# Turning two row groups for the mixture's router inside cross-attention's last half-steps, and splitting the last tiles after the router

### What does this kernel compute?

```python
x = x + self_attention(layernorm(x), ...)
x = x + cross_attention(layernorm(x), ctx, pos, ...)
h = layernorm(x).reshape(2048, 256)
logits = h @ router_w.T                                  # 16 experts
top_vals, top_idx = jax.lax.top_k(softmax(logits), 4)    # then scaled to sum 1
routed = sum over the 4 experts e: comb[:, e] * ((silu(h @ w_gate[e]) * (h @ w_up[e])) @ w_down[e])
shared = (silu(h @ sh_gate) * (h @ sh_up)) @ sh_down     # 704 wide
x = x + routed + sigmoid(h @ sh_gate_w) * shared
```

### What was edited?

- Groups 0 and 1 are turned by TensorE (4 transposes at a time, in place of some of the `busy` matmuls) in half-steps 30 to 33 of cross-attention and copied by ScalarE into a new tile `m_turned`; the buffer of group 0 is then free and group 2 is normalised in half-steps 32 and 33.
- In the mixture the head starts with the transposes of group 2. The transposes of group 3 go to other PSUM banks (`s2[:, 1]`), the logits have two banks and two copies in SBUF, and the steps are ordered so that the logits of one group are made before those of the group ahead are turned back.
- ScalarE's splits of the shared weights are spread otherwise between these steps.
- The high and low parts of groups 2 and 3 are made later: on ScalarE behind the first shared unit, on VectorE between the choice of the experts and the use of the rank sums. The low parts of groups 0 and 1 stay ahead of the router.

```diff
@@ cross_attention, tensor(pe, c)
             if c > DRAIN:
-                busy(nc, g, s1[:, 1, :], 5 if c < NH else 3)
+                busy(nc, g, s1[:, 1, :], 3 if c < NH else 1)
+                g["ahead"]["turn"](pe, c - TURNS_AT)
...
             if c > DRAIN:
-                busy(nc, g, s1[:, 1, :], 2 if c < NH else 4)
+                g["ahead"]["turn"](pe, c - TURNS_AT)
+                busy(nc, g, s1[:, 1, :], 0 if c < NH else 2)
@@ rows_ahead
+    def turn(pe, half):
+        n, a = half // 2, half % 2
+        pe.wait_ge(g["xn_done"], n + 1)
+        pe.wait_ge(g["cross"]["mT_out"], NB)
+        if half:
+            pe.wait_ge(g["x_full"], half)
+        for i in range(2):
+            for k in range(KC):
+                last = nc.tensor.transpose(g["s1"][:, 0, D * i + P * k:D * i + P * k + P], xn[:, n % 2, 2 * a + i, P * k:P * k + P], g["ident"][:])
+        last.then_inc(g["trx_done"], 1)
+
+    def keep(act, half):
+        n, a = half // 2, half % 2
+        act.wait_ge(g["trx_done"], half + 1)
+        src = g["s1"][:, 0, :].rearrange("p (i k t) -> p i k t", i=2, k=KC)
+        nc.scalar.copy(g["turned"][:, n, :, 2 * P * a:2 * P * a + 2 * P].rearrange("p k (i t) -> p i k t", i=2), src).then_inc(g["x_full"], 1)
...
@@ rows_ahead, vector(dve, c)
+        if TURNS_AT + 2 <= c < TURNS_AT + 4:
+            if c == TURNS_AT + 2:
+                dve.wait_ge(g["trx_done"], 2)
+                dve.wait_ge(g["xn_stored"][0], 16)
+            for i in range(2):
+                normalised(dve, 2 * BT + 2 * (c - TURNS_AT - 2) + i)
@@ mixture, scalar
+            split_hi(0)
+            split_hi(1)
+            logits_out(0)
+            turned_out(2)
+            logits_out(1)
+            split_hi(2)
+            turned_out(3)
+            logits_out(2)
+            split_hi(3)
+            split_hi(4)
+            logits_out(3)
+            split_hi(5)
+            def late_parts(n):
+                act.wait_ge(w_lo, NCH)
+                act.wait_ge(x_full, 2 * n + 2)
+                nc.scalar.copy(xhi[n], xf[n]).then_inc(late_hi, 1)
...
-            for u in range(EARLY):
+            unit_out(0)
+            for n in range(ET, NT):
+                late_parts(n)
+            for u in range(1, EARLY):
                 unit_out(u)
@@ mixture, vector
-            last_rows(2)
-            parts(0)
-            last_rows(3)
-            for n in range(1, NR):
-                parts(n)
+            dve.wait_ge(trx_done, 4)
+            dve.wait_ge(xn_stored[1], 16)
+            for b in range(NB - BT, NB):
+                ahead["normalised"](dve, b)
+            for n in range(ET):
+                lower_parts(n)
...
             nc.vector.tensor_copy(slot_no[:], slot_no_i[:])
+            for n in range(ET, NT):
+                lower_parts(n)
             dve.wait_ge(ranks_done, 1)
@@ mixture, tensor
-            transposes(0)
-            for n in range(NR):
-                (logits of n; transposes(n + 1); logits of n turned back)
+            transposes(2)
+            logits(0)
+            transposes(3)
+            logits(1)
+            turn_logits(0)
+            logits(2)
+            turn_logits(1)
+            logits(3)
+            turn_logits(2)
+            turn_logits(3)
@@ hidden(u)
                 pe.wait_ge(x_full, 2 * NR)
+                pe.wait_ge(lgT_out, NR)
                 pe.wait_ge(x_lo, t + 1)
```

More of the change, by code:

```diff
@@ L55 @@
 SHARE_AT = 4
-MOMENTS_AT, ROWS_AT, FETCH_AT = 12, 20, 4
+MOMENTS_AT, ROWS_AT, FETCH_AT, TURNS_AT = 12, 20, 4, 30
 FREQ1 = 10000.0 ** -0.5
@@ L646, in cross_attention @@
     DRAIN = NH - 3
-    g["cross"] = {"init": init, "zeroed": zeroed, "mx": mx, "qk": qk, "v": v, "xcT_done": xcT_done, "x_added": x_added, "steps": (FIRST, LAST)}
+    g["cross"] = {"init": init, "zeroed": zeroed, "mx": mx, "qk": qk, "v": v, "xcT_done": xcT_done, "x_added": x_added, "mT_out": mT_out, "steps": (FIRST, LAST)}
     def half(h):
@@ L957, in normalised, with scalar @@
             last.then_inc(g["xn_done"], 1)
+    def turn(pe, half):
[13 more added lines that the diff above has]
+        nc.scalar.copy(g["turned"][:, n, :, 2 * P * a:2 * P * a + 2 * P].rearrange("p k (i t) -> p i k t", i=2), src).then_inc(g["x_full"], 1)
+    def scalar(act, c):
+        if TURNS_AT <= c < TURNS_AT + 2 * ET:
+            keep(act, c - TURNS_AT)
     def store(sp, n):
@@ L989, in sync @@
                 store(sp, n)
-    return {"normalised": normalised, "store": store, "vector": vector, "gpsimd": gpsimd, "sync": sync}
+    return {"normalised": normalised, "store": store, "vector": vector, "gpsimd": gpsimd, "sync": sync, "scalar": scalar, "turn": turn}
 def attention(nc, io, g, tmp):
@@ L1057, in _ @@
                 step(act, 3, t)
+                rows["scalar"](act, t - BEHIND)
                 if t == -4:
@@ L1087, in mixture @@
     sd = sb("sd", [P, NCH, D])
-    stage = sb("stage", [P, 3584])
+    stage = sb("stage", [P, 3432])
     sg = sb("silu_gate", [P, 2, TT])
@@ L1092, in mixture @@
     xn = g["rows"]
-    xf = [stage[:, KC * TT * (n % 2):KC * TT * (n % 2 + 1)].rearrange("p (k t) -> p k t", k=KC) for n in range(NR)]
-    lgT = stage[0:NE + 1, 2 * KC * TT:2 * KC * TT + TT]
+    xf = [g["turned"][:, n] if n < ET else stage[:, KC * TT * (n - ET):KC * TT * (n - ET + 1)].rearrange("p (k t) -> p k t", k=KC) for n in range(NR)]
+    lgT = [stage[0:NE + 1, 2048 + TT * a:2048 + TT * a + TT] for a in range(2)]
+    turned_ps = {2: s1, 3: s2[:, 1]}
     hot = stage[:].bitcast(BF16)
@@ L1111, in mixture @@
     slot = sb("slot", [P, NB, NE])
-    pick = sb("pick", [P, NB, NE])
+    pick = lg
     counts = sb("counts", [P, NE])
@@ L1160, in mixture @@
     xn_done, xn_stored = g["xn_done"], g["xn_stored"]
-    (trx_done, x_full, x_hi, late_hi, x_lo, lgT_done, lgT_out, logit_done) = (sem("m_" + n) for n in (
-        "trx_done", "x_full", "x_hi", "late_hi", "x_lo", "lgT_done", "lgT_out", "logit_done"))
+    trx_done, x_full = g["trx_done"], g["x_full"]
+    (x_hi, late_hi, x_lo, lgT_done, lgT_out, logit_done) = (sem("m_" + n) for n in (
+        "x_hi", "late_hi", "x_lo", "lgT_done", "lgT_out", "logit_done"))
     top_logit = sem("top_logit")
@@ L1290, in split_hi, with turned_out, logits_out @@
                 nc.scalar.copy(gate_up(0, q, n), raw_gu[:, :, :, P * q:P * q + n]).then_inc(w_hi, 1)
-            for n in range(NR):
-                if n >= 2:
-                    act.wait_ge(x_lo, n - 1)
+            def turned_out(n):
                 for a in range(2):
                     act.wait_ge(trx_done, 2 * n + a + 1)
-                    src = s1[:, a, :].rearrange("p (i k t) -> p i k t", i=2, k=KC)
+                    src = turned_ps[n][:, a, :].rearrange("p (i k t) -> p i k t", i=2, k=KC)
                     nc.scalar.copy(xf[n][:, :, 2 * P * a:2 * P * a + 2 * P].rearrange("p k (i t) -> p i k t", i=2), src).then_inc(x_full, 1)
-                if n < 2:
-                    for q in range(3 * n, 3 * n + 3):
-                        split_hi(q)
+            def logits_out(n):
                 act.wait_ge(lgT_done, n + 1)
[L1303 to L1308, removed]
+                need(act, logit_done, n - 1)
+                nc.scalar.copy(lgT[n % 2], s2[0:NE + 1, 0, n % 2, :]).then_inc(lgT_out, 1)
+            split_hi(0)
[14 more added lines that the diff above has]
+                nc.scalar.copy(xhi[n], xf[n]).then_inc(late_hi, 1)
             def unit_out(u):
@@ L1351, in _, with lower_parts @@
             nc.vector.memset(pr[:, :, NE:NE + 4], -1.0).then_inc(r_dve, 1)
[L1353 to L1360, removed]
+            dve.wait_ge(trx_done, 4)
+            dve.wait_ge(xn_stored[1], 16)
+            for b in range(NB - BT, NB):
+                ahead["normalised"](dve, b)
+            def lower_parts(n):
                 if n < ET:
+                    dve.wait_ge(x_full, 2 * n + 2)
                     nc.vector.tensor_copy(xhi[n], xf[n]).then_inc(x_hi, 1)
@@ L1511, in transposes @@
                 pe.wait_ge(xn_done, n + 1)
-                need(pe, x_full, 2 * n)
+                pe.wait_ge(x_full, 2 * ET)
                 for a in range(2):
@@ L1515, in transposes, with logits, turn_logits @@
                         for k in range(KC):
-                            last = nc.tensor.transpose(s1[:, a, D * i + P * k:D * i + P * k + P], xn[:, n % 2, 2 * a + i, P * k:P * k + P], ident[:])
+                            last = nc.tensor.transpose(turned_ps[n][:, a, D * i + P * k:D * i + P * k + P], xn[:, n % 2, 2 * a + i, P * k:P * k + P], ident[:])
                     last.then_inc(trx_done, 1)
-            transposes(0)
-            for n in range(NR):
+            def logits(n):
                 pe.wait_ge(x_full, 2 * n + 2)
-                need(pe, lgT_out, n)
+                need(pe, lgT_out, n - 1)
                 for k in range(KC):
-                    last = nc.tensor.matmul(s2[0:NE + 1, 0, 0, :], g["wr"][:, k, :], xf[n][:, k, :], start=(k == 0), stop=(k == KC - 1))
```

(12 more changed lines are left out.)

### What did one profiled run look like?

One profiled execution on the slowest core, in us unless ns is written; L12 is line 12 of the kernel. 1 busy time (PEld: TensorE's weight loads), 2 busy tenths in 40 slices (PEclk: granted clock), 3 DMA queues, 4 the chain that ended last, 5 costly groups with the idle time before them and its releaser, 6 DMA issues. The chain is left out here.

```text
span 714.0 us, 18522 instructions
## 1 busy us (share of the span) xinstructions
PE 669.6 (94%) x6914; PEld 508.0 (71%) x6929; DVE 379.3 (53%) x816; ACT 284.6 (40%) x640; POOL 324.6 (45%) x421
## 2 busy tenths in 40 slices
PE   4899999978999999999887999899999999999997
PEld 3767777645787878787753788577777777777885
DVE  3556553435566667776526799452222222222778
ACT  1465555431445454544435422133343333333321
POOL 2367644343222222321006222677777777775332
PEclk9999999999999999999998999999999999999999
DMA  7000000001142111112103980223333333332961
GB/s 216 14 15 10 11 11 13 15 14 31 30 108 38 27 34 29 34 29 60 37 2 103 272 211 1 59 97 104 104 104 104 104 104 104 102 101 88 335 211 44
DMA packets 49558, 55.87 MB, mean 78 GB/s; under 512 B 8463, under 2 KB 43777, under 8 KB 49473
## 3 DMA queue, kind: packets, MB, share of 16 engines
q1 hardware_dynamic: 39124, 33.16, 17.3%
q0 software_dynamic: 7584, 20.72, 8.6%
q10 hardware_dynamic: 2764, 0.80, 0.5%
HBM read 34.34 MB, written 14.55 MB: 68 GB/s over the span
## 5 line engine op out<-in xcount | busy, mean ns | idle before, releaser
L1630 PE MATMUL s<-wx,routed_out 128*128 x316 | 107.8, 464 | 0.5 <-issue 0.5
L1478 DVE TENSOR_TENSOR routed_out<-s,routed_out 128x176 f32<-128x176 f32 x79 | 27.0, 342 | 140.7 <-ACT routed_out L1338 140.6
L753 ACT ACTIVATE b_pt<-s 128x1024 f32<-128x1024 f32 x64 | 63.5, 1020 | 75.1 <-PE s L807 75.1
L1277 POOL DMA_INDIRECT slot_rows<-stage,dest x79 | 78.0, 987 | 27.5 <-issue 18.6
L1250 POOL DMA_INDIRECT routed_in<-normed_rows,token x79 | 77.2, 977 | 24.0 <-issue 20.3
L1649 PE MATMUL last<-wx,routed_out 88*128 x316 | 81.4, 380 | 0.6 <-DVE routed_out L1483 0.6
L735 DVE TENSOR_REDUCE b_mx<-s 128x8 f32<-128x1024 f32 x32 | 39.2, 1225 | 58.6 <-PE s L854 58.6
L1258 POOL TENSOR_TENSOR h_full<-h_full,silu_gate 128x512 f32<-128x512 f32 (+1 forms) x24 | 33.0, 1376 | 80.1 <-ACT h_full L1319 80.1
L1630 PEld LDWEIGHTS s<-wx,routed_out 128*128 128x128 f32 x316 | 54.4, 192 | 18.1 <-issue 1.7
L1649 PEld LDWEIGHTS last<-wx,routed_out 88*128 88x128 f32 x316 | 53.7, 190 | 5.4 <-issue 1.1
L1344 ACT COPY stage<-last 128x256 f32<-128x256 f32 x79 | 29.4, 372 | 61.3 <-PE last L1649 61.3
(11 more groups left out here) (273 smaller groups left out, 1392.7 us busy)
## 6 DMA issues: line engine op xcount, KB each, us to landing
wx<-slot_rows SPq DMA_DIRECT2D x16, 512.0 KB, 7.9
b_qk<-b_rot SPq DMA_DIRECT2D x128, 32.0 KB
wx<-in_w_gate SPq DMA_DIRECT2D x4, 528.0 KB
wx<-in_w_up SPq DMA_DIRECT2D x4, 528.0 KB
wx<-in_w_down SPq DMA_DIRECT2D x4, 528.0 KB
x_sb<-in_x SPq DMA_DIRECT2D x4, 512.0 KB, 6.0
normed_rows<-m_rows SPq DMA_DIRECT2D x4, 512.0 KB, 4.0
out<-x_sb SPq DMA_DIRECT2D x16, 128.0 KB, 3.1
```

The source lines that it names most:

```text
L753: nc.scalar.activation(pt[:, c % 2, u].rearrange("p h q -> p (h q)"), s2[:, u].rearrange("p a n -> p (a n)"), ACT.Exp, scale=HD_B ** -0.5) ...
L1277: nc.gpsimd.indirect_dma_start(out=slot_rows[:, :], out_offset=bass.IndirectOffsetOnAxis(ap=dest[:, n:n + 1].bitcast(U32), axis=0), in_=ys ...
L1630: last = nc.tensor.matmul(s2[:, n % 2, 0, 0:2 * FE], xT[:, n % 2, P * k:P * k + P], wx[:, bass.ds(e, 1), 2 * FE * k:2 * FE * k + 2 * FE].r ...
```

### What were the times without the change?

| | before |
|---|---|
| time, median of 3 (lowest to highest) | 714.08 us (713.95 to 715.39) |
| the profiled execution's own time | 715.75 us |
| its span | 714.0 us |
| TensorE matmul busy | 669.6 us, 94% |
| VectorE busy | 379.3 us, 53% |
| ScalarE busy | 284.6 us, 40% |
| GpSimd busy | 324.6 us, 45% |
| mean granted TensorE clock | 0.992 |

### Did it help?

The kernel now needs 0.79% less time.

| | before | after |
|---|---|---|
| median (lowest to highest), 20 runs each | 716.01 us (713.50 to 727.23) | 711.92 us (707.75 to 722.29) |
| ratio after / before | | 0.9921 (0.9898 to 0.9943) |
| the profiled execution's own time, its span | 715.75, 714.0 us | 708.37, 706.6 us |
| TensorE matmul busy | 669.6 us | 666.4 us |
| mean granted TensorE clock, profiled execution | 0.992 | 0.997 |

Some executions of either kernel run some ten microseconds longer at a lower mean granted clock (0.971 to 0.978 after); the medians contain them, the ratio leaves them out. Of the 714.08 us of the first three runs the ratio makes 708.4 us (706.8 to 710.0), 5.6 us saved (4.1 to 7.3). The forecast of 709.9 us stood for 4.2 us saved.

The account below looks back on a forecast made before the run. The head and VectorE's index chain, nearly level, were taken to bound the gain: units 4.6 us sooner, index chain 4.15 us, up to 0.8 us given back or lost, 4.2 us saved in sum; 709.9 us, range 708.6 to 711.8.

Parts of the forecast that it names:

- The path: Mixture's head, barrier to first shared unit, 18.9 us of TensorE, ScalarE and VectorE taking turns; all 4.2 us saved reaches the end.
- The head's size: Mixture's head: TensorE's remaining work 14.6 us at most, about 14.3 with overlaps; the units start 4.6 us sooner.
- The clock: Head's start: TensorE at half clock, first transposes 1.94 us, first logits 3.47 us where later ones take 1.89.
- The index chain: VectorE behind the head: router starts 6.6 us sooner, two moved low parts (2 x 1.23 us) lie inside, gain 4.15 us.
- The two paths: TensorE's units and VectorE's choice and index tables: nearly level, last one-hot group waited only 0.85 us for TensorE.
- The strongest way to no gain: Late parts and GpSimd's products hold the index chain 3 us more, or cross-attention's end slips: 713.5 us; no chance given.
- Cross-attention's end: Turns inside cross-attention replace idle matmuls and should cost nothing; its end slipping was part of the way to no gain.

### Why was the prediction right?

The main cause of the gain is a shorter head of the mixture, the stretch in which TensorE turns rows and makes the router's logits ahead of the shared expert's first unit. At the same clock it fell from 18.90 to 13.72 us (half clock at its start) and from 16.88 to 11.08 us (full clock; the old head's value is from the kernel before with eleven idle matmuls added ahead of the barrier), so by 5.2 to 5.8 us. The stretch behind it, up to the first gathered rows, grew from 60.8 to 61.5 us. Together that is 79.71 to 75.24 us, or 77.71 to 72.57 us: 4.5 to 5.1 us saved. The kernels as timed have a ratio of 0.9921 (0.9898 to 0.9943), which is 5.6 us, with 4.1 to 7.3 inside the interval.

The forecast of 4.2 us saved was on the low side. It stands inside the interval of the timed ratio, near its edge; the ratio's own 708.4 us lie 0.2 us below the forecast's range of 708.6 to 711.8, and the interval (706.8 to 710.0) reaches into it.

- **The path.** The prediction said that the change acts on the head, where TensorE and ScalarE take turns, and that all of the gain reaches the end. It does: behind the first gathered rows the two kernels take 258.36 and 258.23 us.
- **The head's size, forecast at 14.3 us and 4.6 us less.** At half clock, which the forecast assumed, it is 13.72 us and 5.18 less. The forecast added the durations of TensorE's groups and a whole copy of 0.8 us at the end, 14.6 us, and took off 0.3 for overlaps. The copy stands open for only 0.32 us, because the turning of the group before runs beside it, and the other durations are 0.24 us longer than reckoned: that makes 14.36. The next group of matmuls starts about 0.07 us before the last one's end (376.80 against 375.80 + 1.06), and nine such hand-overs take off 0.64.
- **What the head's parts are worth, at full clock.** With groups 0 and 1 turned in the mixture again the head takes 12.88 us in place of 11.08 (two partly slow groups of matmuls reckoned at full clock), so the turns give 1.80 us. With only the logits' order put back it takes 12.90, so the overlap gives 1.82 us. Of the 5.80 us in all 2.18 us are left. Most of that is probably the old head's wait of 1.58 us before its last logits. ScalarE's copy of the turned group 3 stood behind its high part of group 2 (done at 388.23 us) and behind VectorE's low part of group 1, which frees the buffer (388.47 us); with half clock the wait was 1.19 us, and the high part ended last. In the changed kernel groups 0 and 1 lie in a tile of their own, no copy waits for a low part, and no late part stands between the copies. That share was not measured alone. It is not the move of the late parts behind the router's start: with them made ahead of it again, behind the last copies, the head still takes 11.08 us at full clock.
- **The clock.** The forecast took half clock at the head's start for given. In one profile of the changed kernel it was there and in another not, at 0.50 and 1.00 from 376 to 382 us. It costs 2.6 us there. So of the 7.4 us between the two first profiles' spans some two are the clock and not the order of work. Whether the two kernels meet half clock equally often is open, and with it whether some of the timed 5.6 us is due to it.
- **The index chain (VectorE's choice of the experts and the index tables that the gathers need), forecast to keep 4.15 of 6.6 us.** With half clock in both, the router starts 20.99 us behind the first transposes before and 13.83 us after, 7.2 us sooner, and the moved low parts take 2.35 us out of that, against 2.46 forecast. The two paths are level, as the forecast read from a wait of only 0.85 us: now TensorE waits 0.57 and 0.53 us for VectorE. With the low parts of groups 2 and 3 left out the stretch is 1.34 us shorter.
- **The strongest way to no gain, late parts (the high and low parts of groups 2 and 3) that hold the index chain 3 us more.** It did not come; by the forecast's own terms it would have given 712.9 us and not 713.5. The moved parts cost about 1.3 us where they are. Left ahead of the router they would cost this shortened head more: the stretch behind it then takes 64.44 in place of 61.49 us. TensorE stops 2.51 us for a silu that stands behind the router's exponential on ScalarE, and runs at half clock behind the stop, which costs another 1.5 us. In the old kernel, with the same parts ahead of the router, TensorE waited only 0.55 us for the choice of the experts; there the low part of group 2 was made inside the longer head.
- **Cross-attention's end.** The turns were forecast to cost nothing there. From the start of the output product of an early half-step (226.78 us before, 226.48 after) to the start of the last one (371.93 and 371.65) it is 145.15 and 145.17 us. The gap from there to the first transposes behind the barrier grew from 4.00 to 4.15 us.

The timed ratios of the variants have intervals 0.5 to 2% wide, and so do not rank the parts; what is said of them rests on the lengths of stretches in one trace each. Where nothing was altered these lengths repeat well: the stretch from the first unit to the first gathered rows took 61.49 to 61.52 us in four traces, and 60.81 and 60.83 us in the two of the old order.

### What carries over to other kernels?

Where two profiles differ in a stretch that begins behind a barrier, compare the granted clock there before crediting the change: here 2.0 to 2.6 us of a difference of 7.4 were the clock's. When a head is shortened, work that it used to hide comes into view, so look at what stands in order behind the moved starting point on each engine. Two paths within a microsecond of each other mean that a gain on one is worth only what the other gives up too; here the head's 5.2 us at half clock came with 2.35 us of VectorE's work moved behind the router's start, and the stretch behind the head took 0.7 us back.

### What did the runs show of the hardware?

- Half clock behind this barrier is a matter of the execution: TensorE idled 3.02 us in each of two executions of the changed kernel, and got 1.00 in one and 0.50 in the other.
- With the late parts made ahead of the router the clock fell during the first logits (3.55 us), after transposes at full speed (1.06 us): the drop can come after work has begun again. The same execution was at half clock once more behind an idle stretch of 2.51 us (0.50 from 399 to 401 us), and there too the first 0.6 us of work were still granted 0.95.
- A float32 subtraction on VectorE that takes 1.23 us took 2.17 us beside GpSimd's subtractions (`early_lo`, at 380.87 us after). The Trainium skill ("GPSIMD Engine Reference", 1. Specifications) says that GpSimd's interfaces to SBUF are shared with VectorE, with contention where VectorE reads two inputs from SBUF; the trace agrees.
